# A fused attention and mixture-of-experts kernel: most of the routing lists built in the first part, the weights of three experts prepared in the second

### What is the reference?

```python
logits = x @ router_weight.T + router_bias
topk_logits, topk_idx = jax.lax.top_k(logits, TOP_K)
topk_w = jax.nn.softmax(topk_logits.astype(jnp.float32), axis=-1)
combine = combine.at[jnp.arange(N)[:, None], topk_idx].set(topk_w)
gate_up = jnp.einsum('nd,ejd->nej', x, gate_up_proj) + gate_up_proj_bias
gate, up = jnp.split(gate_up, 2, axis=-1)
gate = jnp.minimum(gate, SWIGLU_LIMIT)
up = jnp.clip(up, -SWIGLU_LIMIT, SWIGLU_LIMIT)
act = (up + 1.0) * gate * jax.nn.sigmoid(SWIGLU_ALPHA * gate)
out = jnp.einsum('nei,edi->ned', act, down_proj) + down_proj_bias
y = jnp.einsum('ned,ne->nd', out, combine.astype(out.dtype))
```

### Which lines change?

The tokens of the first three batches (12 of the 16 tiles) are routed long before the last batch is. The change builds their part of the lists in the first part. New steps in `ORDER`: `list_load` (SP loads tables into `raw`), `list_pre` (PE, 13 matmuls that sum the choices before each token), `list_place` and `list_high` (DVE, 6 small and 2 large operations), `list_low` (DVE, one one-hot matrix for each expert, 128 x 1536), `list_rows` (PE, 12 matmuls of 16 columns for each expert), `list_take` (DVE copies the result). A place for a pair that isn't chosen now counts down from the end, so that it needs no total count. The second part does the same for the last 4 tiles alone: 4 matmuls for each expert, one-hot matrices of 128 x 512, fewer small operations; `take_rows` adds the two parts. All of `list_expert` now comes before the first block's products. Fewer filling matmuls are issued at the start of the second part and at the end of the first; those around the last `den`, `den_turn` and `o_proj` are gone.

In exchange the weights of experts 5 to 7 are no longer loaded and split in the first part (3 loads, 9 pieces on ACT and 9 on DVE). SP issues their loads in the second part, the first two once the second block's rows are turned and all lists are taken, the third when the first one's pieces are done. One piece is split in each of nine successive blocks: the high half on ACT in the passes i = 3 to 11 of the block loop, the low half on DVE one pass later. PE waits for them at blocks 8, 16 and 24, the earliest at which these experts can come.

```diff
+EARLY_E = 5
+LATE_PIECES = [(e, i) for e in range(EARLY_E, E) for i in range(WP)]
...
+            def list_load(b, _):
+                sp.wait_ge(w_lo, EARLY_E * WP)
+                sp.dma_start(lists["numbers"], t["list_no"]).then_inc(list_in, 16)
...
+            def list_place(b, _):
+                done, _ = counted(list_step, 0)
+                pre = sc[:, 1, 0:E * (FIRST + 1)].rearrange("p (e t) -> p e t", e=E)
+                dve.wait_ge(list_pre, 1)
+                done(dve.tensor_copy(base[:], pre[:, :, FIRST]))
+                done(dve.scalar_tensor_tensor(lists["unchosen"], chosen[:, :, 0:FIRST], -1.0,
+                                              route_const["behind"][:, None, 0:FIRST].to_broadcast([P, E, FIRST]), ALU.add, ALU.mult))
+                done(dve.scalar_tensor_tensor(lists["place"], pre[:, :, 0:FIRST], -MIDDLE, lists["unchosen"], ALU.add, ALU.add))
+                done(dve.tensor_scalar(lists["high"], lists["place"], 1 / P, ROUND, ALU.mult, ALU.add))
+                done(dve.tensor_scalar(lists["high16"], lists["high"], ROUND, None, ALU.subtract))
+                done(dve.scalar_tensor_tensor(lists["low16"], lists["high16"], -float(P), lists["place"], ALU.mult, ALU.add))
+
+            def list_high(b, _):
+                done, _ = counted(list_step, 6)
+                over = lambda a: a[:, None, :].to_broadcast([P, HI, E * FIRST])
+                dve.wait_ge(list_in, 16)
+                done(dve.tensor_tensor(lists["high_token"], lists["high_no"], over(lists["high16"].rearrange("p e t -> p (e t)")), ALU.is_equal))
+                done(dve.tensor_tensor(lists["high_token"], lists["high_token"], over(lists["token"]), ALU.mult))
+
+            def list_low_(b, e):
+                need(dve, list_mm, e - LOW_HOT + 1)
+                dve.tensor_tensor(lists["low_hot"][:, e % LOW_HOT], lists["low_no"],
+                                  lists["low16"][:, e, None, :].to_broadcast([P, P, FIRST]), ALU.is_equal).then_inc(list_low, 1)
+
+            def list_take(b, _):
+                dve.wait_ge(list_mm, E)
+                dve.tensor_copy(lists["rows_first"], sc[:, 1, 256:256 + E * HI]).then_inc(list_took, 1)
...
-                stay_awake(AWAKE["den"])
+                if (b, q) != (LAST, QUADS - 1):
+                    stay_awake(AWAKE["den"])
...
+            def list_pre_(b, _):
+                pe.wait_ge(m_cp, B * QUADS)
+                pe.wait_ge(list_in, 16)
+                pe.wait_ge(choose_step, LAST * CHOOSE_STEPS)
+                pre = sc[:, 1, 0:E * (FIRST + 1)].rearrange("p (e t) -> p e t", e=E)
+                pe.matmul(pre, lists["lower"], chosen[:, :, 0:FIRST + 1], start=True, stop=False, skip_group_check=True)
+                for i in range(FIRST):
+                    ins = pe.matmul(pre[:, :, i + 1:], lists["ones"], chosen[:, :, i:i + 1].to_broadcast([P, E, FIRST - i]),
+                                    start=False, stop=(i == FIRST - 1), skip_group_check=True)
+                ins.then_inc(list_pre, 1)
+
+            def list_rows(b, e):
+                pe.wait_ge(list_low, e + 1)
+                for i in range(FIRST):
+                    ins = pe.matmul(sc[:, 1, 256 + e * HI:256 + (e + 1) * HI], lists["low_hot"][:, e % LOW_HOT, :, i],
+                                    lists["high_token"][:, :, e * FIRST + i], start=(i == 0), stop=(i == FIRST - 1))
+                ins.then_inc(list_mm, 1)
...
-            sp.dma_start(high_no, t["high_no"]).then_inc(no_in, 16)
-            sp.dma_start(low_no, t["low_no"]).then_inc(no_in, 16)
             sp.dma_start(flat(bias_d), t["L1_ffn_down_proj_bias"].rearrange("e d -> (e d)")[None, :]
                          .to_broadcast([P, E * D])).then_inc(bias_in, 16)
-            sp.wait_ge(rt, CHOOSE_STEPS + WEIGH_STEPS)
+            sp.wait_ge(rt, PLACE_STEPS + WEIGH_STEPS)
             sp.dma_start(xr_d.rearrange("(t p) c -> p t c", p=P)[:, LAST, D:], combine[:, LAST, :]).then_inc(share_out, 16)
             sp.wait_ge(share_out, 16)
+            sp.wait_ge(x_tr, 2)
+            sp.wait_ge(rows_ok, len(GROUPS))
+            for e in range(EARLY_E, E):
+                need(sp, late_lo, (e - EARLY_E - 1) * WP)
+                load_expert(sp, t, late_raw[e % 2], late_in[e % 2], e)
...
+            def late_high(n):
+                e, i = LATE_PIECES[n]
+                act.wait_ge(late_in[e % 2], ((e - EARLY_E) // 2 + 1) * 2 * 16)
+                cols = slice(i * WSTEP, (i + 1) * WSTEP)
+                act.activation(w[0][:, e, cols], late_raw[e % 2][:, cols], ACT.Copy, scale=WS).then_inc(late_hi, 1)
...
+                    if 0 <= i - LATE_FROM < len(LATE_PIECES):
+                        late_high(i - LATE_FROM)
...
             choose_experts(dve, done, logit[:, LAST, :], const["before"], tmp, chosen[:, :, LAST])
-            assert count[0] == CHOOSE_STEPS
-            dve.wait_ge(sums_mm, 1)
-            dve.tensor_copy(tile_sums[:], tr_ps[:, 0, 0:1].to_broadcast([P, P])).then_inc(sums_ok, 1)
+            done(dve.scalar_tensor_tensor(unchosen[:], chosen[:, :, LAST], -1.0, const["behind"][:, None, LAST].to_broadcast([P, E, T]),
+                                          ALU.add, ALU.mult))
+            done(dve.scalar_tensor_tensor(unchosen[:], unchosen[:], -MIDDLE, base[:, :, None].to_broadcast([P, E, T]), ALU.add, ALU.add))
+            assert count[0] == CHOOSE_STEPS + 2
+            dve.wait_ge(pre_mm, 1)
+            done(dve.tensor_tensor(place[:], pre[:, :, 0:T], unchosen[:], ALU.add))
+            done(dve.tensor_scalar(high[:], place[:], 1 / P, ROUND, ALU.mult, ALU.add))
+            done(dve.tensor_scalar(high16[:], high[:], ROUND, None, ALU.subtract))
+            done(dve.scalar_tensor_tensor(low16[:], high16[:], -float(P), place[:], ALU.mult, ALU.add))
+            assert count[0] == PLACE_STEPS
             dve.wait_ge(rt_exp, 1)
             weigh_experts(dve, done, tmp, chosen[:, :, LAST], combine[:, LAST, :])
-            assert count[0] == CHOOSE_STEPS + WEIGH_STEPS
-
-
-            dve.wait_ge(pre_mm, 1)
-            pre = tr_ps[:, 1, 0:P].rearrange("p (e t) -> p e t", e=E)
-            dve.tensor_copy(token16[:], per_tile(const["token"]))
-            done(dve.tensor_copy(counts[:], tr_ps[:, 1, P:P + E]))
-            done(dve.scalar_tensor_tensor(after[:], pre, -1.0, per_expert(counts), ALU.mult, ALU.add))
-            done(dve.tensor_tensor(after[:], after[:], per_tile(const["token"]), ALU.add))
-            done(dve.tensor_tensor(gap[:], pre, after[:], ALU.subtract))
-            done(dve.tensor_tensor(gap[:], gap[:], chosen[:], ALU.mult))
-            done(dve.tensor_tensor(place[:], after[:], gap[:], ALU.add))
-            done(dve.tensor_scalar(high[:], flat(place), 1 / P, 0.5 / P - 0.5, ALU.mult, ALU.add))
-            done(dve.tensor_scalar(high[:], high[:], ROUND, None, ALU.add))
-            done(dve.tensor_scalar(flat(high16), high[:], ROUND, None, ALU.subtract))
-            done(dve.scalar_tensor_tensor(flat(low16), flat(high16), -float(P), flat(place), ALU.mult, ALU.add))
-            dve.wait_ge(no_in, 2 * 16)
-            done(dve.tensor_tensor(high_hot[:], high_no[:], flat(high16)[:, None, :].to_broadcast([P, HI, P]), ALU.is_equal))
-            done(dve.tensor_tensor(high_token[:], high_hot[:], flat(token16)[:, None, :].to_broadcast([P, HI, P]), ALU.mult))
+            assert count[0] == PLACE_STEPS + WEIGH_STEPS
+            done(dve.tensor_tensor(high_hot[:], lists["high_no"][:, :, 0:E * T], over(flat(high16)), ALU.is_equal))
+            done(dve.tensor_tensor(high_token[:], high_hot[:], over(lists["token_last"]), ALU.mult))
...
-                dve.tensor_copy(rows[:, first * HI:last * HI], dn_ps[:, g % 2, first * HI:last * HI]).then_inc(rows_ok, 1)
+                dve.tensor_tensor(rows[:, at], dn_ps[:, g % 2, at], lists["rows_first"][:, at], ALU.add).then_inc(rows_ok, 1)
...
+            def late_low(n):
+                e, i = LATE_PIECES[n]
+                dve.wait_ge(late_hi, n + 1)
+                cols = slice(i * WSTEP, (i + 1) * WSTEP)
+                dve.scalar_tensor_tensor(w[1][:, e, cols], late_raw[e % 2][:, cols], WS, w[0][:, e, cols],
+                                         ALU.mult, ALU.subtract).then_inc(late_lo, 1)
...
             for e in range(2, E):
                 low_one_hot(e)
-            unit(0)
-            low_half(0)
             take_rows(2)
             take_rows(3)
             for i in range(2, GX + 1):
                 list_rows(i)
+            unit(0)
+            low_half(0)
             unit(1)
             low_half(1)
             take_share(0)
             for i in range(NB):
                 if i + 1 < NB:
                     put_bias(i + 1)
+                    if 0 <= i - LATE_FROM - 1 < len(LATE_PIECES):
+                        late_low(i - LATE_FROM - 1)
                     unit(2 * i + 2)
...
+                if half == 0 and i in FIRST_BLOCK:
```

(23 more changed lines are left out.)

128 lines of the change are left out of this document (76 added, 52 removed).

### What did one profiled run look like?

The page is one execution under the profiler, slowest core; times in us unless marked ns, Lnnn a source line. Parts: engine busy times, 40 slices in busy tenths (PEclk is TensorE's granted clock), DMA queues, the critical chain, the costliest instruction groups (busy, mean ns, idle before and its releaser), DMA issues. The chain is left out here.

```text
span 990.1 us, 18525 instructions
## 1 busy us (share of the span) xinstructions
PE 808.7 (82%) x6324; PEld 508.7 (51%) x6324; DVE 634.9 (64%) x1238; ACT 493.2 (50%) x950; POOL 286.3 (29%) x261
## 2 busy tenths in 40 slices
PE   0682776778876888987887798899999999999993
PEld 0341332233432434432242225489899989998993
DVE  4546657787678876886779932845666666665652
ACT  1210310454353553436548572157777777777772
POOL 6005002210040100001001000236666666666643
PEclk9796688759997997987867799789999999999997
DMA  8421362014230161102544311314444444444432
GB/s 279 115 67 57 110 182 79 32 44 129 49 113 33 37 194 34 49 23 96 178 144 139 120 64 43 109 34 66 67 67 66 66 67 67 66 67 66 65 47 32
DMA packets 72072, 83.22 MB, mean 84 GB/s; under 512 B 10288, under 2 KB 65200, under 8 KB 71856
## 3 DMA queue, kind: packets, MB, share of 16 engines
q1 hardware_dynamic: 57008, 61.25, 20.3%
q0 software_dynamic: 14976, 20.78, 13.0%
HBM read 52.71 MB, written 29.29 MB: 83 GB/s over the span
## 5 line engine op out<-in xcount | busy, mean ns | idle before, releaser
L1600 PE MATMUL gu_ps<-xt,w 128*128 128x256 f16 x1872 | 219.6, 275 | 1.2 <-ACT xt L1321 1.2
L672 ACT ACTIVATE p<-st 128x512 f32<-128x512 f32 x256 | 139.1, 597 | 137.9 <-PE st L1156 137.1
L883 DVE TENSOR_REDUCE neg_max<-sc 128x2 f32<-128x1024 f32 x128 | 156.5, 1222 | 61.9 <-PE sc L1132 60.6
L1600 PEld LDWEIGHTS gu_ps<-xt,w 128*128 (+1 forms) x1872 | 182.6, 99 | 23.6 <-issue 1.9
L1391 POOL DMA_INDIRECT out<-y,block_rows x78 | 125.4, 1608 | 103.4 <-ACT y L1351 83.0
L1614 PE MATMUL dn_ps<-w,h 128*128 (+1 forms) x936 | 108.6, 273 | 0.3 <-DVE h L1518 0.3
L1383 POOL DMA_INDIRECT gx<-xr_d,block_rows x78 | 86.0, 1102 | 51.5 <-DVE block_rows L1491 28.6
L1132 PE MATMUL sc<-kz,sq 48*128 48x512 f16 x256 | 61.9, 453 | 45.9 <-DVE neg_max L883 41.4
L1614 PEld LDWEIGHTS dn_ps<-w,h 128*128 128x128 f16 x936 | 91.5, 98 | 11.2 <-issue 0.6
L580 POOL COPY rden_rows<-rden 128x512 f32<-128x512 f32 x16 | 10.7, 668 | 282.3 <-DVE rden L904 250.1
L1509 DVE TENSOR_SCALAR up<-up 128x512 f32<-128x512 f32 x78 | 33.4, 428 | 83.0 <-ACT up L1337 82.9
(11 more groups left out here) (200 smaller groups left out, 1108.6 us busy)
## 6 DMA issues: line engine op xcount, KB each, us to landing
stack_d<-t SPq DMA_DIRECT2D x16, 256.0 KB, 2.4
raw<-in_gate_up_t SPq DMA_DIRECT2D x4, 1024.0 KB, 5.2
raw_next<-in_gate_up_t SPq DMA_DIRECT2D x4, 1024.0 KB, 5.5
sq<-stack_d SPq DMA_DIRECT2D x16, 192.0 KB, 3.6
kz<-stack_d SPq DMA_DIRECT2D x16, 192.0 KB, 4.7
sq<-stack_d SPq DMA_DIRECT2D x32, 96.0 KB, 2.4
kz<-stack_d SPq DMA_DIRECT2D x32, 96.0 KB, 2.3
ctx_pad<-in_ctx SPq DMA_DIRECT2D x4, 512.0 KB, 4.3
```

The source lines that it names most:

```text
L672: act.activation(p32[:, n // 2 % RING, 2 * (n % 2) + i, :], st[:, i, :], ACT.Exp, scale=QSCALE).then_inc(s_exp, 1)
L883: dve.tensor_reduce(neg_max[:, qt, :, pair], sc[:], AX.X, ALU.max, negate=True).then_inc(m_max, 1)
L1600: ins = pe.matmul(gu_ps[:, 2 * half + g, q * ROWS:(q + 1) * ROWS], weights(i, wi, slice(col, col + P)), xt[:, i % 2, kd, xi, :], start=(j ...
```

### How long did it take before?

| what | value |
|---|---|
| median of three executions | 985.96 us |
| the profiled execution, its own time | 991.85 us |
| its span, first to last instruction | 990.1 us |
| PE busy | 808.7 us (82%) |
| DVE busy | 634.9 us (64%) |
| ACT busy | 493.2 us (50%) |
| POOL busy | 286.3 us (29%) |
| mean granted clock of PE | 0.88 of full |

### Faster or slower?

The edit saved 1.0% of the run time.

The changed kernel took 980.18 us (median of 7 runs, 974.84 to 980.77). The kernel before, run beside it, took 990.53 (median of 7 that hold the three shown above, 985.22 to 995.27). The ratio is 0.990, with a 95% interval of 0.9865 to 0.9931, so 7 to 13 us faster. In a second comparison, with 12 and 35 runs, the medians were 980.62 and 988.76 and the ratio 0.990 again (0.9868 to 0.9932). The profiled execution took 980.18 us, its span is 978.4.

The account below looks back on a forecast made before the run. It took PE to bound the expert blocks, so only the stretches around the barrier could change: +3.5 us at the first part's end and -10.5 at the second's start, together -7.0 from 985.96 to 979.0 us, range 973.0 to 985.5.

Parts of the forecast that it names:

- The three places: Stretch before the first part's last products, chain from those to the barrier, start of the second part; together -7.0 us.
- Step 4: Between den and den_turn: 24 list matmuls of experts 1 and 2 replace six fillers; +0.5 us, bounds 0 and +0.8.
- Step 5: Behind o_proj: the eighth one-hot matrix waits for a slot and delays the second o_add; +1.8 us, bounds +1.3 and +2.1.
- Step 9: First expert blocks: the low clock behind the narrow matmuls goes; -0.9 us, bounds -2.7 and +1.4.
- Step 10: Expert blocks: the late ACT and DVE pieces fit in those engines' waits; cost 0.
- Step 6: At o_proj: narrow matmuls in place of fillers may lower PE's clock; +1.2 us, bounds 0 and 5.6.
- Step 8: Behind the first products: 64 list matmuls go, -4.2 us, and the third block's gather wait, -0.8; copied-rows wait of 1.20 stays.
- Step 7: Start of second part: shorter list work brings the first products earlier; -4.6 us, between 2.9 and 5.8 earlier.
- Steps 1 and 2: Before the first part's last products: splits removed and list_pre added; together 0.0 us, between -5.4 and +1.8.
- Step 3: Around the reciprocal and behind o_norm: DVE's list work fits in its idle time; cost 0.
- Rival D: Shares' transfer delays the first gather, leaving 1.0 us of Step 7; half of o_proj slow: -1.8, 984.2 us; chance 0.08.
- Rival C: Late loads of experts 5 and 6 hold up the fourth and fifth blocks' gathers: -2, 984 us; chance 0.08.

Follow-up runs that it names:

- the eighth list's late place: Changed kernel with the eighth list's one-hot matrix and products moved behind stats_a, with 20 fillers ahead of turn4, then 10; with 10, 980.66 us, ratio 0.9909.
- fillers back: Changed kernel with the filling products put back around the last den, den_turn and ahead of o_proj; 983.31 us against 980.62.
- the doubled pieces: Changed kernel with each of the nine late pieces done twice, second result unread; first to last y_raw 313.2 us and not 310.3.
- the late weights alone: Kernel before with only the weights of experts 5 to 7 loaded and split in the blocks, lists as before; ratio 1.0052, slower by 5 us.
- the last kernel: Changed kernel with all tried reorderings together, fillers restored, no narrow list product between last pv and o_proj's end; 979.94 us, 0.993 of the kernel before.

### Why the prediction held, step by step

The forecast was 979.0 us, the time 980.18. That the two are so near is in part luck. The base of 985.96 was 4.6 us below the median in the comparison that counts, and the gain of 7.0 was 3.4 below its 10.4. The three places gave 6.3 us at a like clock. Steps 4, 5, 9 and 10 came within 0.3 us of the forecast, but steps 6 and 8 missed by 1.5 and 1.1 us one way and step 7 by 1.6 the other.

- **Steps 1 and 2**, 0.0: +0.1 at a like clock (26.37 against 26.24). The 1.3 us by which the profile of the changed kernel is shorter are the clock's. `list_pre` took 0.76 (0.22 and 0.54) and not 1.2, the splits gave some 0.3 and not 1.2: right, with both terms too large.
- **Step 3**, 0: right; the one-hot matrices lie in VectorE's idle time and `o_add` isn't later for the first four.
- **Step 4**, +0.5: +0.2. 24 products took 1.61 us, 0.067 each: the row decides, and not the floor of about 25 ns of the Trainium skill (TensorE: Matmul & The Clock Gate, "Back-to-back issue gap"). Another 0.2 us ahead of `o_proj` is `den_turn`, which took 0.79 and not 0.60 while the clock fell.
- **Step 5**, +1.8: +1.5, and the eighth list's late place bears the mechanism out: `o_add` came 0.1 us behind `o_proj` there.
- **Step 6**, +1.2: +2.7, a whole slow half. Every profile with the fillers out shows 9.84 to 9.96 us, every one with them in 7.14 or 7.15. I had weighed the row of the 64 narrow products and then taken less than it said. The Trainium skill (TensorE: Matmul & The Clock Gate, "HAM oscillation") puts a fall down to idle gaps between bursts; the trace disagrees for this one, since in "fillers back" TensorE was busy without a gap for the 3.7 us before it fell, with narrow products for most of them. Why 60 narrow ones left the clock alone later in that profile stays open.
- **Step 7**, -4.6: -6.2, the term furthest off, and 0.4 beyond its early end. The first list came 5.2 us earlier as worked out. What I mis-sized is the wait for the shares' transfer: this 16 KB took 1.9 us and not 4.8, so the gather started at once.

```profile
xr_d<-combine SPq DMA_DIRECT2D x1, 16.0 KB, 1.9
```

This follows the kernel and not the execution. The three kernels that load the list tables (two parts of 512 KB) just behind the barrier show 4.8, 4.1 and 4.1 us, and there the 1 MB of the bias, issued behind the tables, is still in flight. The eleven without these loads show 1.7 to 2.0, and the bias has landed. The change itself took the loads away, and I priced the transfer by a row that still had them. That they are the cause is read from these rows; no run moved them alone. Rival D needed that wait and fell with it.
- **Step 8**, -5.0: -3.9. The lists behind the products (4.0) and the wait for the gather (0.8) went as forecast, but the wait for `xt` grew from 1.20 to 2.12 us. I had said it stays. The copy stands behind `unit(1)` on ScalarE, which the 4.2 us of list products had covered; the experiment with the copy moved takes 1.35 us of it away.
- **Step 9**, -0.9: -0.8, from start to start of the rows. The second block's products and the turning ahead of them run at full speed (-1.8 and -0.4), but the first 48 take 7.95 and not 6.58 (+1.4). The low stretch only moved forward.
- **Step 10**, 0: right. Blocks stay at 8.31 us; the doubled pieces put the cover at some 0.4 us a block, less than the row of ScalarE's waits (1.22) made it look.

The end of the first part came to +4.7 us at a like clock (+3.5 forecast), the start of the second to -11.0 (-10.5). Rival C didn't happen in this kernel, but the late weights alone show that it is real and worth 4.4 us: what kept it off is that the change's lists also bring the gathers forward, ahead of the loads. My text didn't see that the two halves need each other. Of the base, the three runs had a median of 985.96 and 35 later ones 988.76; from that one my 7.0 us would have given 981.8.

### What carries over to other kernels?

A kernel with many short gaps can differ by 13 us before it reaches the edited place. Pick a row just ahead of the first edit, measure stretches from it, and compare only stretches with the same granted clock; two profiles of one kernel then agree to 0.1 us where 12 runs can't tell 3 us. At another clock the same instructions took 1.4 us more in 25. Before a row prices a transfer, ask whether the change leaves the same loads in flight beside it. When the head of a chain gets shorter, ask for each wait that "stays" what had covered it. Moving bulk loads is free only while no small gather is waited for at that time; write down which transfer will be in flight beside them.

### What did the runs show of the hardware?

- TensorE's clock can fall without a gap. It fell from 2.4 to 1.2 GHz in "fillers back" behind 3.7 us without idle time, with 36 products of sixteen columns among them, and in the last kernel behind some 70 with a gap of 0.92 us. With full-width products in their place it stayed full ahead of `o_proj`. But 60 in a row (3.82 us) and, between full-width products, 24 in a row left it alone.
- Such a product took 0.062 to 0.075 us at the end of the first part (60 in 3.74 us, 12 in 0.90). In the second part it took 0.040 at the full clock (24 in 0.95 us) and 0.083 at the low one (24 in 2.00).
- A 16 KB transfer to memory took 1.7 to 2.0 us in eleven profiles and 4.1 to 4.8 in the three where two loads of 512 KB and one of 1 MB had been issued 3 to 5 us before it and the last was still in flight.
- Beside loads of 3 MB an indirect gather took 6.2 us to land in the median and not 3.0, and the one that TensorE waited for came 6.6 us behind its last issue.
- A four-element `pow` on GpSimd took 1.64 us and not 1.01 when a VectorE operation with two SBUF inputs had started 0.17 us before it. The Trainium skill (SBUF — State Buffer, "Who interferes with whom") says that these two contend for a shared read port and that the second to issue waits for the first. The trace agrees: 0.78 us of the VectorE operation were left, and the root was 0.63 longer.
